# Graph attention: fewer signals from TensorE per group of edges, and one wait fewer

**Profile.** How to read it: one execution, slowest core, us unless ns; L and a number is a source line. 1 busy time by engine, 2 the same in 40 slices (tenths; PEclk the granted TensorE clock), 3 DMA queues, 4 the chain that set the end, 5 groups by cost and what they waited for, 6 DMA issues and landing times. The chain is left out here.

```text
span 6485.7 us, 135713 instructions
## 1 busy us (share of the span) xinstructions
PE 5220.5 (80%) x35890; PEld 3523.2 (54%) x35891; DVE 4026.9 (62%) x12083; ACT 2464.8 (38%) x9191; POOL 3450.1 (53%) x3692
## 2 busy tenths in 40 slices
PE   5567777777777777787789578888888988888888
PEld 3345555555555555555545245555555555555555
DVE  4546666666666666666677356666666666666663
ACT  3333444444444444444422023333343433343334
POOL 3355555555555555555534465555555555555550
PEclk8879888999899999999989789999999999999998
DMA  4467666666666666666556444444444444444341
GB/s 142 135 181 212 186 190 188 192 190 189 190 189 191 190 190 191 188 190 185 176 173 219 129 135 121 127 125 127 124 129 125 131 122 124 124 127 124 115 125 32
DMA packets 530784, 1012.12 MB, mean 156 GB/s; under 512 B 78704, under 2 KB 316228, under 8 KB 530482
## 3 DMA queue, kind: packets, MB, share of 16 engines
q0 software_dynamic: 222064, 682.28, 36.7%
q1 hardware_dynamic: 183208, 177.93, 8.7%
q10 hardware_dynamic: 125274, 149.65, 7.6%
HBM read 877.62 MB, written 135.15 MB: 156 GB/s over the span
## 5 line engine op out<-in xcount | busy, mean ns | idle before, releaser
L932 POOL DMA_INDIRECT at_kv<-kv_rows,at_idx x1760 | 1674.8, 952 | 1236.3 <-remote 493.0
L1912 POOL DMA_INDIRECT rm_xg<-tx_rows,rm_src x1568 | 1489.3, 950 | 1172.1 <-PE rm_pa L1959 551.8
L1959 PE MATMUL rm_pa<-rm_xg,rm_oh 128*126 x3750 | 1116.5, 417 | 236.4 <-issue 105.0
L2325 DVE SCALAR_TENSOR_TENSOR rm_acc<-rm_acc,rm_kp,rm_pa 126x256 f32<-126x256 f32 x1875 | 897.3, 479 | 474.1 <-PE rm_pa L1959 161.7
L1959 PEld LDWEIGHTS rm_pa<-rm_xg,rm_oh 128*126 128x126 f32 x3750 | 659.6, 197 | 600.4 <-issue 509.5
L1123 ACT ACTIVATE at_ex<-at_p_s,at_ntop 128x128 f32<-128x128 f32 x1760 | 501.4, 367 | 1049.3 <-DVE at_ntop L1201 723.1
L1064 PE MATMUL at_p_o<-at_kv,at_pt 128*64 128x129 f32 x7040 | 602.4, 288 | 227.7 <-issue 196.4
L1029 PE MATMUL at_p_k<-g_ident,at_kv 128*128 128x128 f32 x3520 | 549.5, 302 | 210.0 <-issue 119.5
L1219 DVE SCALAR_TENSOR_TENSOR at_acc<-at_acc,at_fac,at_p_o 128x129 f32<-128x129 f32 x1760 | 612.7, 348 | 155.7 <-remote 82.6
L1193 DVE TENSOR_REDUCE at_cmax<-at_p_s 128x4 f32<-128x512 f32 x440 | 301.1, 684 | 602.9 <-DMA pre_rows_i<-pad_edge_type,pre_edge_i 572.2
L2133 ACT ACTIVATE rm_pr<-rm_psc,rm_ntop 126x126 f32<-126x126 f32 x1200 | 421.7, 364 | 628.1 <-DVE rm_ntop L2352 411.8
(11 more groups left out here) (315 smaller groups left out, 6969.0 us busy)
## 6 DMA issues: line engine op xcount, KB each, us to landing
at_row<-rows ACTq DMA_DIRECT2D x220, 256.0 KB
agg_rows<-rm_acc SPq DMA_DIRECT2D x300, 126.0 KB
rm_st<-agg_rows ACTq DMA_DIRECT2D x75, 504.0 KB
rm_srow<-agg_rows ACTq DMA_DIRECT2D x75, 504.0 KB
tx_rows<-up_tx SPq DMA_DIRECT2D x49, 768.0 KB, 3.6
at_kv<-kv_rows,at_idx POOLq DMA_INDIRECT x1760
rm_xg<-tx_rows,rm_src POOLq DMA_INDIRECT x1568
sums<-at_acc SPq DMA_DIRECT2D x196, 64.5 KB
```

Of the source, the lines that this page charges most:

```text
L932: eng.indirect_dma_start(out=kv[j][:, c, 16:16 + KV], out_offset=None, in_=t.kv, in_offset=bass.IndirectOffsetOnAxis(ap=idx[:, o:o + 1], a ...
L1912: eng.indirect_dma_start(out=xg[:, g % XR, :], out_offset=None, in_=t.tx, in_offset=bass.IndirectOffsetOnAxis(ap=of[:, g:g + 1], axis=0),) ...
L1959: eng.matmul(p_a[q % BANKS][0:WR, 0:D], oh[:, q % OR, :], xg[:, bass.ds(at[q], 1), :].rearrange("p g c -> p (g c)"), start=True, stop=True ...
L2325: v_.scalar_tensor_tensor(acc[:, q % AR, :], acc[:, (q - 1) % AR, :], kp[0:WR, q % AR:q % AR + 1], p_a[q % BANKS][0:WR, 0:D], ALU.mult, AL ...
```

**Starting point.**

- time, median of 3: 5311.19 us (5310.01 to 5316.54)
- span of the profiled execution: 6485.7 us
- busy share of the span: PE / DVE / POOL / ACT: 80% / 62% / 53% / 38%
- gathers of the attention phase (L932): 1760, mean 952 ns each

**Computes.**

```python
enh = node_features + 0.1 * query_emb[None, :]
Q = (enh @ Wq + bq).reshape(N, H, D)          # H = 4 heads of D = 64
K = (enh @ Wk + bk).reshape(N, H, D)
V = (enh @ Wv + bv).reshape(N, H, D)
mod_k = K[src] + 0.2 * rel_w[edge_relations][:, None, :]
scores = einsum('ehd,ehd->eh', Q[dst], mod_k) / D ** 0.5
ex = exp(scores - segment_max(scores, dst)[dst])
w = ex / segment_sum(ex, dst)[dst]
agg = segment_sum(w[:, :, None] * V[src], dst)
# then: @ Wo, residual, layer norms; second layer: six relations, attention between them
```

**Patch.** The semaphore `k_ps` counted two for each group (one for each half of the keys) and now counts one, given by the last product. `o_ps` counted two for each group (one for each pair of chunks) and now counts one, after the second pair. All waits on them are rewritten to the new counts: VectorE takes the low keys when both halves are done, and begins its sums when both pairs are. TensorE's wait for the loaded rows, `row_in`, is made in every second group alone, since two groups share one load.

```diff
@@ gather, GpSimd
-                            eng.wait_ge(o_ps, (u - U) * 2 + 2)
+                            eng.wait_ge(o_ps, u - U + 1)
...
-                            eng.wait_ge(k_ps, (u - U) * 2 + 2 * BEHIND + 6)
+                            eng.wait_ge(k_ps, u - U + BEHIND + 3)
@@ turn_keys, TensorE
                     for k in range(2):
-                        eng.matmul(p_k[k][:, :], relw[:, :].bitcast(F32R), hot[j % 2][:, :], start=False, stop=True
-                                   ).then_inc(k_ps, 1)
+                        mm = eng.matmul(p_k[k][:, :], relw[:, :].bitcast(F32R), hot[j % 2][:, :], start=False, stop=True)
+                    mm.then_inc(k_ps, 1)
@@ scores, TensorE
-                    eng.wait_ge(row_in[j // 2 % 4], (u - j) * 4 + 32)
+                    if j % 2 == 0:
+                        eng.wait_ge(row_in[j // 2 % 4], (u - j) * 4 + 32)
@@ weigh, TensorE
-                        mm.then_inc(o_ps, 1)
+                    mm.then_inc(o_ps, 1)
@@ take_keys, ScalarE
-                    eng.wait_ge(k_ps, u * 2 + 2)
+                    eng.wait_ge(k_ps, u + 1)
@@ one_hots, VectorE
-                        eng.wait_ge(k_ps, u * 2 - 2)
+                        eng.wait_ge(k_ps, u - 1)
@@ take_keys, VectorE
-                    eng.wait_ge(k_ps, u * 2 + 1)
+                    eng.wait_ge(k_ps, u + 1)
@@ merge, VectorE
-                    if c % 2 == 0:
-                        eng.wait_ge(o_ps, u * 2 + c // 2 + 1)
+                    if c == 0:
+                        eng.wait_ge(o_ps, u + 1)
```

**Effect.** The edit hardly moved the run time (+0.38%).

The changed kernel took 5331.01 us (median of 5 runs, 5328.39 to 5338.03); the kernel before took 5313.94 us beside it (5 runs, 5310.01 to 5316.87). The ratio is 1.0038, 95% interval 1.0027 to 1.0049: slower, by 17 us between the medians and 20 us by the ratio, where 5299 us was forecast.

What follows compares the result with a forecast made beforehand. The prediction took the attention loop to be bound by a ring through TensorE and VectorE, with no engine full. Its sum was 5311 - 15 - 18 + 21 = 5299 us, 8 in 10 between 5255 and 5345.

Steps and rivals of the forecast that it cites:

- No engine is full; TensorE is nearest: Attention loop, 440 groups: no engine full, TensorE nearest; VectorE waits most for its signals, 294.8 of 1,500 us before the maxima.
- a ring closes through VectorE's taken keys: Attention loop: VectorE's taken keys let TensorE turn the next, after 0.68 us idling; then node product, scores, VectorE again.
- A wait of TensorE is worth 0.067 us, 15 us in all: Attention loop: each further wait on TensorE costs 0.067 us; dropping it 220 times saves 15 us.
- two signals are worth 18 us: Attention loop: dropping two of TensorE's six signals a group saves an estimated 0.02 us, worth 18 us.
- the gap that priced it: TensorE's gap before the node product, 0.37 us with four waits ahead, against 0.17 us with one before turning the shares.
- Later keys and sums cost a third of 64 us: Attention loop: VectorE's later low keys and first sum add 23 and 41 us, mostly absorbed before the maxima; 21 us charged.
- The strongest way to the slower side: Attention loop: later sums delay VectorE's following steps unabsorbed, signals cost nothing; 64 us on, 15 off, 5360 us; slower: chance 0.23.

Runs made afterwards that it cites:

- weighed values' signal alone: The kernel before with only o_ps counting one a group, so VectorE begins its sums after both pairs; 5320.18 us, ratio 1.0022.

**Why the prediction was wrong.**

The time was forecast at 5299 us, slightly faster, with 5255 to 5345 us as the range; it was 5331.01 us against 5313.94, ratio 1.0038. The number fell in the range by luck: the direction was wrong, and none of the terms of the sum is what moved the time. The failed step is that only the attention loop was taken to change. The place of VectorE's later code was put at nothing, and it cost all of the loss.

**The main cause.** The change shortened VectorE's program in the attention code, and so moved the loop of the second layer, which is not in the diff, by 30 instructions. There VectorE's jump back to the loop's head became dearer: the gap from VectorE's last work of a turn to its first instruction of the next, which lies on the chain of work, grew from 1.97 to 3.01 us in the mean of 21 turns, and these turns together took 22.6 us more. Two kernels show it. With the whole change and 30 idle instructions on VectorE ahead of the loop, the kernel took 5308.84 us, as before (5308.93). With none of the change and 98 idle instructions there, the kernel took 5331.03 us, ratio 1.0038, the same ratio as the whole change.

**"No engine is full; TensorE is nearest, and a ring closes through VectorE's taken keys."** This step failed. It was read from an execution that spans 6485.7 us where the kernel takes 5311; in it GpSimd was busy 873 of 1,500 us and its idle time looked like slack. In an execution of 5309.1 us the four gathers of a group follow each other without rest, 0.95 us and 0.30 us between them, and from first to last they take 2222.7 us before and 2221.2 us after. GpSimd sets the pace of attention, although TensorE's busy share is the larger one (1301 of 1,500 us against 1136). TensorE waits for the rows that GpSimd fetches (196 us of 1,500), and no row of this execution shows it waiting for VectorE's keys. The long execution has such waits, 31.8 of 1,500 us, but the 0.68 us of idling from which the ring was read are put down to nothing in their row.

**A wait of TensorE is worth 0.067 us, 15 us in all; two signals are worth 18 us.** The wait measured nothing: leaving out the repeated wait alone gave ratio 1.0005 (0.9996 to 1.0014), where 15 us would be 0.9972, and the gap that priced it stayed (115.9 us in 298 gaps before, 115.5 in 299 after, though every second one has a wait less). The whole change with the loop back in its place gave 1.0002 (0.9993 to 1.0011), where the sum says 0.9977. No run took the signals apart from what they delay: merging the keys' signal alone gave 1.0000 (0.9991 to 1.0009), and in the sum its gain and its delay nearly cancel. That both are zero follows from the pace: the gathers take as long before as after. The lateness of the signals, from which the 18 us were drawn, belonged to the long execution: in the undisturbed one VectorE's wait before the maxima is 108.7 us of 1,500, not 294.8.

**Later keys and sums cost a third of 64 us.** The keys are taken later, as said: VectorE's wait for them grew from 40.6 to 66.8 us in 1,500 us. That the idle time before the maxima takes this up was right, and it did so wholly: 108.7 us fell to 83.0. The first sum waits for nothing that a row shows. The term is zero, not 21 us, as the attention phase did not get longer.

**The strongest way to the slower side** was named as the later keys and sums delaying every later step of VectorE in each group, 5360 us. The time did come out slower, but not by that way: the attention phase kept its length.

**What the code's place does, as far as it is shown.** The instruction queue moves packets of 8,192 bytes. In the second layer's loop (458 instructions of VectorE, 91.99 us a turn) such packets recur some 26 us apart in the long straight part; 26 of 91.99 us is about 130 instructions (an estimate). They move with the code. One of them comes near each jump back, at nearly the same place in every turn. Worked out from the packet records of the traces and VectorE's jumps, 21 turns each:

| kernel | jump at instruction | packet, us from the jump | jump to next instruction, mean us | turn, us |
|---|---|---|---|---|
| before | 2715 | 3.5 to 2.2 ahead | 3.15 | 91.99 |
| whole change and 30 idle instructions | 2715 | 3.5 to 2.2 ahead | 3.19 | 91.97 |
| weighed values' signal alone | 2690 | 0.3 ahead to 1.1 behind | 3.44 | 92.49 |
| whole change | 2685 | 0.3 to 1.3 behind | 3.84 | 93.07 |
| before and 98 idle instructions | 2813 | 0.3 to 1.3 behind | 3.84 | 93.05 |

With blocks of 128 instructions, the jump at 2715 lies 27 past the boundary at 2688, the one at 2690 lies 2 past, and the ones at 2685 and 2813 lie 3 short of one. These blocks are worked out from that estimate and from the like times of 2685 and 2813, 128 apart. If they are right, a jump back just at a boundary is the dear one here. In all five another packet follows 1.0 to 2.6 us behind the jump. The likely reading is that the first packet is the block behind the loop and the second the block of the loop's head, and that in the dear kernels the first is still under way when the jump asks for the second. No run took this apart, and the place of the head moved along with that of the jump, so their shares stay open.

The Trainium skill, page "Runtime: NRT & Kernel Launch", section "Instruction fetch mechanics", says that a taken branch whose target is not in the fetched window has to fetch it before execution goes on. The traces agree with this as far as they go: at each jump back in these turns 2.8 to 4.5 us pass before VectorE's next instruction, and a packet of the instruction queue starts in that time. No run shows that the fetch is what takes it. The same section of the Trainium skill gives blocks of 16 KiB or 256 instructions; the packets of the queue that is seen here are 8,192 bytes, and a loop moved by 98 instructions to 2813 behaves like one at 2685, 128 away, so here the measurement speaks for 128 on VectorE.

**What to carry to other kernels.**

Before reading slack from a profile, put its span beside the timed runs: in one 22% longer, waits and idle time are not those of the kernel, and the engine that sets the pace can look idle. When a small edit moves the time by some tenths of a per cent, compare loop for loop, those that the diff does not touch too, since adding or removing instructions on an engine moves every later loop of that engine. How much such a move can cost was measured here for one loop of VectorE alone. Idle instructions at a point where the engine waits anyway put the loop back and so separate the edit from its place: here 30 of them gave back all 0.38%.

**What the runs showed of the hardware that was not expected.**

A jump back of VectorE leaves a gap of 1.97 us (before) or 3.01 us (after the change) in the mean, on the chain of work, in a loop of 458 instructions; the place of the code alone changes the turn from 91.99 us to 93.05 us. In the attention loop the code moved and got shorter too, but its turn of eight groups took 40.4 us before and after, as it goes at GpSimd's pace. Six signals of TensorE in each group or four, and a wait of TensorE more or less in every second group, made no difference that 11 runs can show.
